# Two layers with eight experts each: lower parts of the weights in place, four and five weight slots, the expert loop written out

## The diff under test

The lower part of each weight is now written where the low 16 bits of the same float32 word were, so that no second buffer is needed, and GpSimd writes it in pieces of 1024 elements. The freed memory holds more experts at once: four slots in layer 0 and five in layer 1. Experts 0 to 2 of layer 0 are loaded ahead and split before the first scatter; expert 3 is loaded into the memory of the attention weights once these have been used, and split after the last scatter. In layer 1, experts 0 to 2 are split before the first norm, expert 3 after the first scatter. SyncE now loads expert e + 4 or e + 5 when expert e is done. TensorE's loop over experts 1 to 6 is written out, and so is GpSimd's. Two small buffers of attention (`on`, `oT`) share memory with `ye` and `xe`.

```diff
--- before.py
+++ after.py
...
+SLOTS = (4, 5)
+PIECE = 1024
...
-        on = sb("on", [P, H0, DH0])
-        oT = sb("oT", [P, KF, P])
...
-        w_high = wslot[:].rearrange("p s n -> p (s n)").bitcast(BF16).rearrange("p (s n t) -> p s n t", s=2, t=2)[
-            :, :, :, 1]
-
-        area_q = sb("area_q", [P, NT * KD * 2 * P + NT * H1 * (DH1 + 1) + 2 * 4 * P])
+        on = ye[:].rearrange("p s a d -> p (s a d)").rearrange("p (h d) -> p h d", h=H0)
+        oT = xe[:].rearrange("p s a d -> p (s a d)").rearrange("p (f n) -> p f n", f=KF)
+
+        area_q = sb("area_q", [P, max(NT * KD * 2 * P + NT * H1 * (DH1 + 1) + 2 * 4 * P, W0)])
-        am = area_q[:, o + NT * H1 * (DH1 + 1):].rearrange("p (b a n) -> p b a n", b=2, a=4)
+        am = area_q[:, o + NT * H1 * (DH1 + 1):o + NT * H1 * (DH1 + 1) + 2 * 4 * P].rearrange(
+            "p (b a n) -> p b a n", b=2, a=4)
-        w_low1 = (area_q[:, 0:SECOND[0]].bitcast(BF16).rearrange("p (s n) -> p s n", s=2),
-                  area_w[:, W0:W0 + SECOND[1]].bitcast(BF16).rearrange("p (s n) -> p s n", s=2))
-        w_low2 = area_w[:, 0:KF * D].bitcast(BF16).rearrange("p (s n) -> p s n", s=2)
+        wflat = wslot[:].rearrange("p s n -> p (s n)")
+        w_at = ((wflat[:, 0:W0], wflat[:, W0:2 * W0], area_q[:, 0:W0], area_w[:, 0:W0]),
+                (wflat[:, 0:W1], wflat[:, W1:2 * W1], wflat[:, 2 * W1:3 * W1], area_w[:, 0:W1], area_w[:, W1:2 * W1]))
+        w_low, w_high = ([[a.bitcast(BF16).rearrange("p (n t) -> p n t", t=2)[:, :, part] for a in w_at[m]]
+                          for m in range(2)] for part in range(2))
...
                 if more:
-                    self.low1_ready, self.low2_ready = sem(f"{name}_low1_ready"), sem(f"{name}_low2_ready")
-        w_load, w2_load = ([[sem(f"{n}{m}{s}") for s in range(2)] for m in range(2)] for n in ("w_load", "w2_load"))
+        w_load, w2_load = ([sem(f"{n}{s}") for s in range(SLOTS[1])] for n in ("w_load", "w2_load"))
+        low1_ready, low2_ready = sem("low1_ready"), sem("low2_ready")
...
-        def product_parts(out, s, high_at, low, low_at, x_high, x_low, first, last, narrow):
+        def product_parts(out, L, w, at, x_high, x_low, first, last, narrow):
             if narrow:
-            nc.tensor.matmul(out, w_high[:, s, high_at:high_at + P], x_high, start=first, stop=False)
-            nc.tensor.matmul(out, w_high[:, s, high_at:high_at + P], x_low, start=False, stop=False)
-            return nc.tensor.matmul(out, low[:, s, low_at:low_at + P], x_high, start=False, stop=last)
+            high, low = (parts[L][w][:, at:at + P] for parts in (w_high, w_low))
+            nc.tensor.matmul(out, high, x_high, start=first, stop=False)
+            nc.tensor.matmul(out, high, x_low, start=False, stop=False)
+            return nc.tensor.matmul(out, low, x_high, start=False, stop=last)
-        def split_first_pe(pe, m, n, s, before=True, narrow=True):
+        def split_first_pe(pe, m, n, before=True, narrow=True):
+            s = n % 2
-            pe.wait_ge(m.low1_ready, n + 1)
+            pe.wait_ge(low1_ready, E * L + n + 1)
             for f in range(KF):
                 if f == BEHIND and before:
...
                 for j in range(2 if L == 0 else 1):
                     for k in range(KD):
-                        mm = product_parts(ps[:, 1 + f % 4, j * R:(j + 1) * R], s, o, w_low1[L], o,
+                        mm = product_parts(ps[:, 1 + f % 4, j * R:(j + 1) * R], L, n % SLOTS[L], o,
-        def split_second_pe(pe, m, n, s, narrow=True):
+        def split_second_pe(pe, m, n, narrow=True):
-            pe.wait_ge(m.low2_ready, n + 1)
+            pe.wait_ge(low2_ready, E * L + n + 1)
             for d in range(KD):
                 for f in range(KF):
                     if d == 0:
-                    mm = product_parts(ps[:, (5, 7)[d], 0:R], s, SECOND[L] + o, w_low2, o,
+                    mm = product_parts(ps[:, (5, 7)[d], 0:R], L, n % SLOTS[L], SECOND[L] + o,
...
         def moe_pe(pe, L):
-            def next_rows(s, loaded):
-                pe.wait_ge(m.x_load[s], loaded)
-                rows_in_pe(pe, m, s)
+            def next_rows(n):
+                pe.wait_ge(m.x_load[n % 2], 32 * ((n + 1) // 2))
+                rows_in_pe(pe, m, n % 2)
-            split_first_pe(pe, m, 0, 0, before=False, narrow=False)
-            next_rows(1, 32)
+            split_first_pe(pe, m, 0, before=False, narrow=False)
+            next_rows(1)
-            split_second_pe(pe, m, 0, 0, narrow=False)
+            split_second_pe(pe, m, 0, narrow=False)
-            with pe.Fori(0, E // 2 - 1) as it:
-                split_first_pe(pe, m, 2 * it + 1, 1)
-                next_rows(0, 32 * it + 32)
-                split_second_pe(pe, m, 2 * it + 1, 1)
-                cols_pe(pe, L, 2 * it + 2)
-                split_first_pe(pe, m, 2 * it + 2, 0)
-                next_rows(1, 32 * it + 64)
-                split_second_pe(pe, m, 2 * it + 2, 0)
-                cols_pe(pe, L, 2 * it + 3)
+            for n in range(1, E - 1):
+                split_first_pe(pe, m, n)
+                next_rows(n + 1)
+                split_second_pe(pe, m, n)
+                cols_pe(pe, L, n + 1)
-            split_first_pe(pe, m, E - 1, 1, before=False)
-            split_second_pe(pe, m, E - 1, 1)
+            split_first_pe(pe, m, E - 1, before=False)
+            split_second_pe(pe, m, E - 1)
...
-        def low_first(pool, L, s, loaded):
-            pool.wait_ge(w_load[L][s], loaded)
-            nc.gpsimd.tensor_tensor(w_low1[L][:, s, :], wslot[:, s, 0:SECOND[L]], w_high[:, s, 0:SECOND[L]],
-                                    ALU.subtract).then_inc(main[L].low1_ready, 1)
-
-        def low_second(pool, L, s, loaded):
-            pool.wait_ge(w2_load[L][s], loaded)
-            o = SECOND[L]
-            nc.gpsimd.tensor_tensor(w_low2[:, s, :], wslot[:, s, o:o + KF * D], w_high[:, s, o:o + KF * D],
-                                    ALU.subtract).then_inc(main[L].low2_ready, 1)
+        def low_pieces(L, s, first, end):
+
+            for c in range(first, end, PIECE):
+                at = slice(c, c + PIECE)
+                ins = nc.gpsimd.tensor_tensor(w_low[L][s][:, at], w_at[L][s][:, at], w_high[L][s][:, at], ALU.subtract)
+            return ins
+
+        def low_parts(pool, L, e):
+            s = e % SLOTS[L]
+            turn = e // SLOTS[L] + 1 + (E // SLOTS[0] if L == 1 and s < SLOTS[0] else 0)
+            pool.wait_ge(w_load[s], 16 * turn)
+            low_pieces(L, s, 0, SECOND[L]).then_inc(low1_ready, 1)
+            pool.wait_ge(w2_load[s], 16 * turn)
+            low_pieces(L, s, SECOND[L], SECOND[L] + KF * D).then_inc(low2_ready, 1)
         def moe_pool(pool, L):
-            with pool.Fori(1, E // 2) as it:
-                for s in range(2):
-                    low_first(pool, L, s, 16 * it + 16)
-                    low_second(pool, L, s, 16 * it + 16)
+            for e in range(4, E):
+                low_parts(pool, L, e)
...
             for s in range(2):
+        def load_first(sp, L, blob, e):
+            s = e % SLOTS[L]
+            sp.dma_start(w_at[L][s][:, 0:SECOND[L]], one_expert(blob, e)[:, 0:SECOND[L]]).then_inc(w_load[s], 16)
+
+        def load_second(sp, L, blob, e):
+            s, width = e % SLOTS[L], (W0, W1)[L]
+            sp.dma_start(w_at[L][s][:, SECOND[L]:width], one_expert(blob, e)[:, SECOND[L]:width]
+                         ).then_inc(w2_load[s], 16)
+
         def moe_sp(sp, L, blob, width, next_blob=None):
             for s in range(2):
-
-            def load_first(L, blob, e, s):
-                sp.dma_start(wslot[:, s, 0:SECOND[L]], one_expert(blob, e)[:, 0:SECOND[L]]).then_inc(w_load[L][s], 16)
-
-            def load_second(L, blob, e, s):
-                width = (W0, W1)[L]
-                sp.dma_start(wslot[:, s, SECOND[L]:width], one_expert(blob, e)[:, SECOND[L]:width]
-                             ).then_inc(w2_load[L][s], 16)
             def store_rows(e, s):
...
             for e in range(E):
                 if e + 2 < E:
-                    load_first(L, blob, e + 2, e % 2)
-                    sp.wait_ge(m.y_full, KD * (e + 1))
-                    load_second(L, blob, e + 2, e % 2)
+                if e + SLOTS[L] < E:
+                    load_first(sp, L, blob, e + SLOTS[L])
                 if e:
+                if e + SLOTS[L] < E:
+                    sp.wait_ge(m.y_full, KD * (e + 1))
+                    load_second(sp, L, blob, e + SLOTS[L])
...
             if next_blob is not None:
-                for s in range(2):
-                    load_first(1, next_blob, s, s)
-                    load_second(1, next_blob, s, s)
+                for e in range(SLOTS[1]):
+                    load_first(sp, 1, next_blob, e)
+                    load_second(sp, 1, next_blob, e)
         def one_expert(blob, e):
...
             for n in range(8):
-            for s in range(2):
```

(21 more changed lines are left out.)

## The program it belongs to

```python
h = tok(x, weight)                                   # 512 tokens, 256 wide
h = h + attn0(layernorm(h), Wq, Wk, Wv, Wo)
h = h + ffn0(layernorm(h), gate, w1, w2, w3)         # top 2 of 8 experts, inner width 1024
h = h + attn1(layernorm(h), wq, wk, wv, wo, rf)
h = h + ffn1(layernorm(h), Wg, alpha, ln_w, ln_b, fc1_w, fc1_b, fc2_w, fc2_b)

# ffn0, for each expert e with its weight in the routing
g, u = x @ w1[e], x @ w3[e]
out += (silu(g) * u) @ w2[e] * routing[e]
# ffn1
a = gelu(layernorm(x, ln_w[e], ln_b[e]) @ fc1_w[e] + fc1_b[e])
out += (a @ fc2_w[e] + fc2_b[e]) * routing[e]
```

## Baseline

| what | value |
|---|---|
| time, median of 3 runs | 387.95 us |
| lowest and highest run | 385.94, 393.71 us |
| span of the profiled execution | 383.1 us (its own timed value is not given) |
| TensorE matmul busy over the span | 339.8 us (89%) |
| VectorE busy | 233.4 us (61%) |
| GpSimd busy | 189.2 us (49%) |
| ScalarE busy | 164.6 us (43%) |
| DMA moved | 64.54 MB |

### Its profile

One profiled execution on the slowest core, in us unless ns is written; L12 is line 12 of the kernel. 1 busy time (PEld: TensorE's weight loads), 2 busy tenths in 40 slices (PEclk: granted clock), 3 DMA queues, 4 the chain that ended last, 5 costly groups with the idle time before them and its releaser, 6 DMA issues.

```text
span 383.1 us, 9111 instructions
## 1 busy us (share of the span) xinstructions
PE 339.8 (89%) x3456; PEld 290.9 (76%) x3471; DVE 233.4 (61%) x771; ACT 164.6 (43%) x402; POOL 189.2 (49%) x103
## 2 busy tenths in 40 slices
PE   4999999999887989988988894899999699999875
PEld 3888878987777988888884782788889487877762
DVE  1842254243455455665657928576878777788876
ACT  1145445144414434444442344777772244444440
POOL 0010950202218399899996077002144407989963
PEclk9999999999998999999999998899999689999998
DMA  8999910000002788797813910000000057889723
GB/s 277 427 399 427 428 44 1 29 2 27 0 3 73 275 322 325 286 338 283 351 36 99 361 80 0 2 0 2 2 29 29 29 170 253 290 291 308 258 68 116
DMA packets 15875, 64.54 MB, mean 168 GB/s; under 512 B 2912, under 2 KB 8032, under 8 KB 11104
## 3 DMA queue, kind: packets, MB, share of 16 engines
q1 hardware_dynamic: 14304, 59.88, 42.2%
q0 software_dynamic: 1536, 4.20, 3.5%
HBM read 54.70 MB, written 9.37 MB: 167 GB/s over the span
## 4 chain that ended last, share of the span: by engine, by line
PE 60%; DVE 16%; POOL 9%; DMA 5%; issue 4%; ACT 4%; DVEq 0%; SPq 0%; POOLq 0%
PE ps L539 8%; PE ps L892 6%; POOL area_q L1105 6%; PE ps L894 5%; PE ps L893 5%; DMA wslot<-blob_dram 4%; PE ps L546 4%; PE ps L1343 4%; PE ps L597 4%; PE ps L574 4%; PE ps L1355 3%; PE ps L1541 3%; PE ps L1331 3%; PE ps L558 2%; POOL area_w L1111 2%
## 5 line engine op out<-in xcount | busy, mean ns | idle before, releaser
L892 PE MATMUL ps<-xeT,wslot 128*128 128x0 bf16 (+1 forms) x384 | 71.6, 226 | 15.3 <-POOL area_q L1105 5.1
L893 PE MATMUL ps<-xeT,wslot 128*128 128x0 bf16 (+1 forms) x384 | 71.1, 225 | 0.0
L1105 POOL TENSOR_TENSOR area_q<-wslot 128x4096 bf16<-128x4096 f32 x8 | 56.1, 7013 | 22.7 <-DMA wslot<-blob_dram 22.7
L1111 POOL TENSOR_TENSOR area_w<-wslot 128x2048 bf16<-128x2048 f32 x16 | 57.6, 3602 | 2.4 <-DMA wslot<-blob_dram 2.4
L892 PEld LDWEIGHTS ps<-xeT,wslot 128*128 128x128 bf16 x384 | 38.3, 100 | 22.7 <-issue 10.5
L894 PE MATMUL ps<-xeT,area_q 128*128 128x0 bf16 (+1 forms) x256 | 46.3, 225 | 0.0
L892 PE MATMUL ps<-hid,wslot 128*128 128x0 bf16 (+1 forms) x256 | 45.0, 221 | 0.2
L893 PE MATMUL ps<-hid,wslot 128*128 128x0 bf16 (+1 forms) x256 | 44.8, 220 | 0.0
L894 PE MATMUL ps<-hid,area_w 128*128 128x0 bf16 (+1 forms) x256 | 44.8, 220 | 0.0
L1105 POOL TENSOR_TENSOR area_w<-wslot 128x2048 bf16<-128x2048 f32 x8 | 28.8, 3600 | 26.9 <-DVE xn L266 14.4
L981 DVE TENSOR_TENSOR ps<-act_g,ps 128x160 f32<-128x160 f32 x64 | 21.0, 328 | 34.1 <-ACT act_g L939 32.1
(11 more groups left out here) (196 smaller groups left out, 799.1 us busy)
## 6 DMA issues: line engine op xcount, KB each, us to landing
wslot<-blob_dram SPq DMA_DIRECT2D x24, 1024.0 KB, 5.6
wslot<-blob_dram SPq DMA_DIRECT2D x8, 2048.0 KB, 8.0
slots_dram<-hid SPq DMA_DIRECT2D x8, 544.0 KB, 11.2
xe<-slots_dram SPq DMA_DIRECT2D x14, 128.0 KB, 4.8
slots_dram<-ye SPq DMA_DIRECT2D x14, 128.0 KB, 5.0
area_x<-x_dram SPq DMA_DIRECT2D x4, 384.0 KB, 6.1
area_w<-wq_dram SPq DMA_DIRECT2D x1, 1024.0 KB, 9.1
area_w<-wk_dram SPq DMA_DIRECT2D x1, 1024.0 KB, 11.0
```

Of the source, the lines that this page charges most:

```text
L892: nc.tensor.matmul(out, w_high[:, s, high_at:high_at + P], x_high, start=first, stop=False)
L893: nc.tensor.matmul(out, w_high[:, s, high_at:high_at + P], x_low, start=False, stop=False)
L1105: nc.gpsimd.tensor_tensor(w_low1[L][:, s, :], wslot[:, s, 0:SECOND[L]], w_high[:, s, 0:SECOND[L]], ALU.subtract).then_inc(main[L].low1_rea ...
L1111: nc.gpsimd.tensor_tensor(w_low2[:, s, :], wslot[:, s, o:o + KF * D], w_high[:, s, o:o + KF * D], ALU.subtract).then_inc(main[L].low2_read ...
```

## On the chip

New time over old: 1.0098, so slower.

| | before | after |
|---|---|---|
| time, median of 20 runs each | 390.49 us | 394.53 us |
| lowest and highest | 385.61, 393.71 us | 389.63, 405.35 us |
| ratio after / before | | 1.0098, 95% interval 1.0065 to 1.0131 |
| profiled execution: time, span | not given, 383.1 us | 396.18, 394.5 us |

The change makes the kernel 1% slower; 376.5 us was forecast. Two traces of the kernel before exist: the one shown above (383.1 us), at the low end of its times, and a second one of an execution that took 387.51 us (385.8 us span). The table cuts the spans at TensorE's first and last expert matmul of each layer (differences of those matmuls' times in the traces, us). The two outer columns lie further apart (11.4 us) than the medians (4.0 us): the trace of after is of a slow execution, as 8 of its 20 were, and the ratio above compares fast ones.

A forecast was written before the change was run, and what follows sets the result against it. GpSimd was taken to bound layer 0's experts before the change, TensorE after it. 387.95 - 11 (layer 0's experts) - 1.5 (loop) + 1 (clock and start-up at stage ends) = 376.5 us, range 371 to 382.5.

The forecast's parts named there:

- The step that failed: Layer 0, during attention: experts 0 to 2 loaded and split while TensorE is the limit and GpSimd mostly idle; no cost counted.
- The term for layer 0's experts: Layer 0, expert 2's start to expert 7's: 54.1 us shrink to 5 x 8.8 = 44; with 1.1 us ahead, 11 us off.
- TensorE would take over from GpSimd as the limit: Layer 0's expert stage: experts 4 to 7 split by about 175 us, TensorE reaching expert 7 no sooner than about 183.
- In-place writing: Lower parts of the experts' weights: GpSimd still needs 10.6 us per layer 0 expert when writing every second bf16 in place.
- The strongest way to the other side: In-place writing at 15.9 us per expert, late experts 5 to 7, held-up layer 1 norms and scatters, issue gaps: about 393 us.
- Layer 1's slots: Layer 1's experts: TensorE and VectorE set the 7.7 us cycle, GpSimd needs 7.2 us, so more slots bring little.
- The loop: TensorE's written-out expert loop: removes issue gaps such as 0.64 us at every second expert in layer 1, 1.5 us in all.

## Afterwards

### Why the prediction was wrong, and where it was right

- **Main cause.** The kernel became 1% slower (394.5 against 390.5 us) although layer 0's experts got 6 us shorter, since GpSimd's additional early work was laid over VectorE chains that TensorE waits for. In these traces VectorE's copies, casts and scalings of several elements from SBUF to SBUF, and its tensor_tensor with both inputs in SBUF, did not finish before the GpSimd tensor_tensor that was running: a copy of 16 elements took 1.87 us instead of 0.17, and the scaling of keys and values in layer 1's attention 10.7 us, where it took 6.9 in the kernel before and takes 2.0 with GpSimd out of the way. With the same slots, loads, pieces and written-out loop, and only GpSimd's work moved to where VectorE has no such instructions, the kernel took 375.2 us, ratio 0.9686 (0.9606 to 0.9766) to before. Moving it in layer 1 alone gave 383.9 us, a ratio of 0.9879 (0.9813 to 0.9946) against 1.0098 (1.0065 to 1.0131) unmoved. In layer 0 the traces alone show it; the time with expert 2's split moved there (391.45 us) is not clear of noise.
- **The step that failed** is that splitting experts ahead, during attention, is free because TensorE is the limit there and GpSimd is idle. That GpSimd is idle was right; that its work costs others nothing was not. In traces of 383.1 and 394.5 us layer 0's experts start 5.5 us later, most of it three instructions of the router at 1.8 us and not 0.17, and the stretch to layer 1's is 10.3 us longer. Of these, 3.8 us are a lower clock that a trace without the additional slots has too, 3.8 us the longer scaling of keys and values, and 2.7 us come behind it, with a TensorE wait of 1.5 us at a VectorE scaling of 16 elements among them. The trace of before showed the sign: in the same chain, with GpSimd's instruction running, one VectorE tensor_tensor of 256 elements took 3.72 us, and the next ones 0.41 us. The Trainium skill says so too (SBUF — State Buffer, "Who interferes with whom"): VectorE in a two-port mode, or with two SBUF inputs while GpSimd reads SBUF, and GpSimd share a port pair which one instruction holds to its end. The trace agrees in which kinds wait: those that read PSUM, or one column with a scalar from memory, kept their durations.
- **The term for layer 0's experts** had the right sign and was too large. The forecast took 44 us from expert 2's start to expert 7's, by 8.8 us per expert, read off the shortest one; measured were 48.5 us against 54.1. In the trace of before TensorE's work on one expert went from 8.5 to 10.8 us, as experts have different numbers of tokens. That TensorE would take over from GpSimd as the limit was right: nothing waits for the lower parts any more.
- **In-place writing** costs GpSimd nothing by itself, as was forecast as the likelier case: 10.58 us per expert in one instruction per half, 11.15 us in pieces of 1024. The strongest way to the other side, half as much again for the strided writing, did not happen; the slow-down came by another way, which the forecast touched only in naming norms and scatters that GpSimd would hold up.
- **Layer 1's slots** bring little, as forecast. With GpSimd's work moved off VectorE's chains in both layers, two slots instead of five gave 66.0 us for its experts instead of 64.0, and a ratio to before of 0.9644 (0.9582 to 0.9705), where five gave 0.9686.
- **The loop** was taken at 1.5 us. Written out alone in the kernel before it gave 384.0 us, ratio 0.9876 (0.9794 to 0.9958); 1.7 to 2.5 us of that are seen in layer 1's experts, the rest is not explained.
- **What layer 0's four slots are worth** shows beside a kernel with two slots, the loop written out and layer 1's chain freed (381.2 us, ratio 0.982, 0.9742 to 0.9899, layer 0's experts 85.6 us): with four slots they take 78.8 us. The interval of the ratio with four and five slots (0.9606 to 0.9766) just overlaps, that with four and two (0.9582 to 0.9705) does not.
- **That 375.2 us lies near the forecast** of 376.5 us is in part luck. The forecast had 11 us from layer 0's experts and nothing from the stretch between the expert stages; the traces show 7.3 us (86.01 to 78.75) and 6.6 us (102.4 to 95.8), and 4.9 us of the latter are a collision that the kernel before had already (scaling of keys and values 6.9 us, then 2.0).
- **A second-order loss.** In TensorE's wait of 9.4 us in layer 1's attention (238.6 to 248.0 us) its granted clock fell to 0.50, the level of 1.2 GHz, and it rose only at 252: from 248 to 252 us TensorE ran 18 matmuls at 0.50, and 35 at 1.00 with the wait gone. By these counts some 2 us were lost (an estimate). Windows (PE, PEld, DVE, ACT, POOL busy, granted clock, DMA share, GB/s), first of the kernel after, then of the one with GpSimd's work moved in layer 1 alone:

```profile
240.00:250.00 10.00, 2.01 (x10) 1.82 (x12) 9.12 (x11) 3.15 (x6) 6.02 (x3) 0.59 0.00 0
```
```profile
240.00:250.00 10.00, 10.00 (x86) 8.24 (x82) 6.70 (x11) 8.28 (x14) 10.00 (x7) 1.00 0.01 2
```

### What to carry to other kernels

Work moved to an idle GpSimd is not free: before placing it, list the VectorE instructions of that stretch which read and write SBUF alone, and see whether another engine waits for them. If it does, hold GpSimd back with a semaphore until the chain is over, and let it work beside VectorE instructions that read PSUM. Cutting GpSimd's instruction into short pieces is no way out: pieces of 512 and 256 elements made it worse (413.3 us in a single run, and 424.2 us, against 394.5 with 1024 and 394.0 with up to 4096). Look at the kernel as it is, too: the one before this change had such a collision, and with GpSimd held back there as well as TensorE's loop written out it took 381.2 us, against 384.0 with the loop alone (their intervals overlap; the traces show the scaling of keys and values at 2.0 us and not 3.4).

### What the runs showed of the hardware that was not expected

- A VectorE instruction can be kept out over a whole series of short GpSimd instructions: 22.5 us over pieces of 256 elements, 17.6 us over pieces of 512, while with 1024 the longest took 3.4 us (a norm that was passed over once, at the end of one piece, and got in when the series ended). What decides whether a waiting instruction gets in is open. The section of the Trainium skill cited above has the port pair held for one instruction; that a waiting VectorE instruction does not get it next is in these runs only.
- The same program's end took 3.8 us more or less by TensorE's clock alone: 16 matmuls in 5.1 us at a granted clock of 1.00, or in 8.9 us at 0.53. A single trace of before and one of after can differ by as much without any change.
